# Routed expert tiles: a third row buffer, gathers ahead of the weight loads, tile widths set a tile early, and fifteen weight conversions moved from the shared down projection into tiles 0 to 2

**Trace summary.** One profiled execution on the slowest core, in us unless ns is written; L12 is line 12 of the kernel. 1 busy time (PEld: TensorE's weight loads), 2 busy tenths in 40 slices (PEclk: granted clock), 3 DMA queues, 4 the chain that ended last, 5 costly groups with the idle time before them and its releaser, 6 DMA issues.

```text
span 3604.7 us, 60543 instructions; the slowest of 8 cores (3531.6 to 3604.7 us)
## 1 busy us (share of the span) xinstructions
PE 3208.2 (89%) x26162; PEld 1724.4 (48%) x26237; DVE 996.3 (28%) x2248; ACT 1374.7 (38%) x1659; POOL 561.6 (16%) x681
## 2 busy tenths in 40 slices
PE   4889898999999989999997788898988879788996
PEld 2444444544544444444443333465566555565454
DVE  3423244344444344101111122222222122222111
ACT  3659899999999951000000000011111111111111
POOL 1000000000000000122000000222333232233121
PEclk8999999999999999999998998998989889898997
DMA  9787767767767556699676998548477574768744
GB/s 199 158 149 117 158 127 153 159 123 156 153 123 154 100 132 103 101 127 125 101 117 132 174 176 187 192 102 270 92 245 193 143 219 125 211 154 218 234 125 82
DMA packets 112841, 550.50 MB, mean 153 GB/s; under 512 B 30656, under 2 KB 31168, under 8 KB 74816
## 3 DMA queue, kind: packets, MB, share of 16 engines
q0 software_dynamic: 65488, 419.07, 58.1%
q1 hardware_dynamic: 47088, 127.57, 12.5%
HBM read 748.31 MB, written 252.28 MB: 278 GB/s over the span
## 4 chain that ended last, share of the span: by engine, by line
PE 72%; DMA 14%; issue 7%; ACT 4%; DVE 3%; POOL 0%; SPq 0%; POOLq 0%; ACTq 0%; DVEq 0%
PE psS L943 19%; PE psS L856 16%; PE psV L960 8%; PE psV L748 7%; PE psV L916 6%; PE psS L733 6%; PE psQ L781 4%; DMA x2s<-x_r 4%; DMA xg<-xn_r,tabs 3%; DMA wq_b<-wq 3%; ACT pb L1063 2%; PE psS L682 1%; PE psJ L766 1%; DMA wqr<-wq_b 1%; DMA sgu_sb<-sgu 1%
## 5 line engine op out<-in xcount | busy, mean ns | idle before, releaser
L1063 ACT ACTIVATE pb<-psS 128x1024 bf16<-128x1024 f32 x1024 | 961.1, 1064 | 51.2 <-PE psS L733 48.3
L943 PE MATMUL psS<-xgT,gu 128*128 128x0 bf16 x5280 | 667.5, 292 | 74.2 <-issue 74.0
L856 PE MATMUL psS<-xlnT,sgu_sb 128*128 128x512 bf16 x2816 | 613.0, 381 | 8.2 <-DMA sgu_sb<-sgu 6.3
L943 PEld LDWEIGHTS psS<-xgT,gu 128*128 128x128 bf16 x5280 | 477.5, 103 | 221.9 <-issue 56.9
L1096 ACT ACTIVATE sl<-psS 128x512 bf16<-128x512 f32 x165 | 98.4, 597 | 1020.7 <-PE psS L943 931.1
L733 PE MATMUL psS<-qT,kT 64*128 64x512 bf16 x2048 | 406.0, 393 | 49.2 <-ACT pb L1063 40.1
L856 PEld LDWEIGHTS psS<-xlnT,sgu_sb 128*128 128x128 bf16 x2816 | 276.1, 98 | 342.6 <-DMA sgu_sb<-sgu 6.8
L748 PE MATMUL psV<-va,pb 128*128 128x65 bf16 x8192 | 433.0, 195 | 2.4 <-DVE pvc L1199 1.2
L960 PE MATMUL psV<-wd,hT 128*128 128x0 bf16 x2640 | 413.2, 307 | 22.5 <-DVE ysb L1549 18.6
L748 PEld LDWEIGHTS psV<-va,pb 128*128 128x128 bf16 x8192 | 314.3, 98 | 242.5 <-issue 215.0
L916 PE MATMUL psV<-sdn,hA 128*128 128x512 bf16 x1344 | 309.5, 387 | 70.4 <-DVE osb L1523 69.6
(11 more groups left out here) (181 smaller groups left out, 1990.8 us busy)
## 6 DMA issues: line engine op xcount, KB each, us to landing
egu_b<-egu POOLq DMA_DIRECT2D x176, 512.0 KB
edn_b<-edn POOLq DMA_DIRECT2D x64, 704.0 KB
xb<-x SPq DMA_DIRECT2D x32, 1024.0 KB, 10.2
wqr<-wq_b SPq DMA_DIRECT2D x121, 256.0 KB, 5.2
sgu_sb<-sgu POOLq DMA_DIRECT2D x22, 1024.0 KB, 10.0
x_r<-xb SPq DMA_DIRECT2D x16, 1024.0 KB, 9.0
x2s<-x_r SPq DMA_DIRECT2D x64, 256.0 KB, 12.7
out<-osb SPq DMA_DIRECT2D x64, 256.0 KB, 13.5
```

What stands on the lines that cost most here:

```text
L856: ins = t.matmul(ps, sgu[:, o:o + P], xln(tb, kc, 0, 512), start=(kc == 0), stop=(kc == KC - 1))
L943: ins = t.matmul(psS[:, o:o + 512].shape_from_register(n_tok), gu(ic)[:, k:k + P], xgT[:, 512 * kc:512 * (kc + 1)].shape_from_register(n_tok),
L1063: own.mark(s.activation(pb[:, 1024 * (it % 3):1024 * (it % 3 + 1)], psS[:, 1024 * (it % 2):1024 * (it % 2 + 1)], AF.Exp, scale=SCALE), s_ex)
```

**Old kernel.**

| | before |
|---|---|
| median of 3 runs | 3613.1 us (3599.18 to 3888.72) |
| profiled execution | 3606.47 us, span 3604.7 us |
| spans of the 8 cores | 3531.6 to 3604.7 us |
| mean granted TensorE clock of the cores | 0.939 to 0.950 |
| PE busy | 3208.2 us (89%) |
| chain that ended last | PE 72%, DMA 14%, issue 7%, ACT 4%, DVE 3% |
| shared down product, 1921 to 2308 us | 387 us, PE busy 317.40, DMA share 0.88 |
| routed tiles | from 2308 us to the end |

**Reference program.**

```python
def _L0_ffn_ref(...):
    B, S, H, I, E, TOP_K, NS = (2, 2048, 2048, 1408, 8, 2, 2)
    x = hidden_states.reshape(-1, h)
    probs = softmax(x @ router_w.T)
    topk_w, topk_idx = jax.lax.top_k(probs, TOP_K)
    topk_w = topk_w / jnp.sum(topk_w, axis=-1, keepdims=True)
    combine = zeros((T, E)).at[arange(T)[:, None], topk_idx].add(topk_w)
    # for each expert e:
    #   moe_out += combine[:, e] * (silu(x @ gate_w[e]) * (x @ up_w[e]) @ down_w[e])
    shared = silu(x @ s_gate_w + s_gate_b) * (x @ s_up_w + s_up_b) @ s_down_w + s_down_b
    return moe_out + shared

x = x + attention(layernorm(x))
x = x + _L0_ffn_ref(layernorm(x), ...)
```

**Modification.** Four things. A third row buffer `xg2` is laid over the attention's memory matrix, so that three gathers of the next tile are issued ahead of its gate/up weight loads, and only the fourth behind them (before: two and two). The transposes of the fourth gather move from down chunk 1 to chunk 2. The width registers are doubled: each of a tile's five widths is loaded during the tile before (for tile 0 during the last quarter of the shared down product), one after every second gate/up group, where before all five were loaded at the start of the tile. The 15 conversions of the last expert are issued in tiles 0 to 2, five in each, one after every second gate/up weight load, and no longer during the shared down product; the wait for the last one stands ahead of the loads of tile 4. The loads of tiles 1 to 3 read the view of the weights that leaves out the last expert, as tile 0 did.

```diff
--- before.py
+++ after.py
@@ -103,7 +103,7 @@
 JB, JP = job_tables()
 
 
-TURN_AT = {(0, 0): 2, (0, 1): 3, (1, 0): 4, (1, 1): 5, (1, 2): 6, (1, 3): 7}
+TURN_AT = {(0, 0): 2, (0, 1): 3, (1, 0): 4, (1, 1): 5, (2, 2): 6, (2, 3): 7}
 
 SEQ = [(0, 0), (0, 1), (0, 2), (1, 0), (0, 3), (1, 1), (1, 2), (1, 3)] + [
     (c, tb) for c in range(2, SC) for tb in range(NB)]
@@ -158,6 +158,7 @@
     upper = per.sb("upper", [P, P], BF16)
     ones_bf = per.sb("ones_bf", [P, P], BF16)
     rout = per.sb("rout_sb", [P, KC * 8], BF16)
+    MEMN = per.off
     memn = per.sb("memn", [P, 4 * 514], BF16)
     mixw = per.sb("mixw_sb", [P, 1], F32)
     wmix = per.sb("wmix", [P, 1], F32)
@@ -264,6 +265,7 @@
     xg1 = dd.sb("xg1", [P, D], BF16)
     gu0 = dd.sb("gu0", [P, GUW], BF16)
     sl = dd.sb("sl", [P, 2 * 512], BF16)
+    xg2 = Region(nc, MEMN).sb("xg2", [P, D], BF16)
     gu3 = dd.sb("gu3", [P, 8 * GUW], BF16)
     wd12 = dd.sb("wd12", [P, 2 * PW], BF16)
     assert dd.off <= rt2i.off - 256, (dd.off - R1, rt2i.off - R1)
@@ -305,7 +307,7 @@
         return t[:, PW * o:PW * (o + 1)]
 
     def xg(q):
-        return xg1 if q % 2 else xg0
+        return (xg0, xg1, xg2)[q % 3]
 
     def vbank(b, i):
         return (1024, 1536, 0, 512)[i] if b == 0 else 1024 + 512 * (i % 2)
@@ -343,7 +345,7 @@
     s_sdb = sem("s_sdb")
     s_hot, s_gap, s_rexp, s_rt = sem("s_hot"), sem("s_gap"), sem("s_rexp"), sem("s_rt")
     s_tab, s_tabl = sem("s_tab"), sem("s_tabl")
-    s_xg = [sem(f"s_xgr{i}") for i in range(2)]
+    s_xg = [sem(f"s_xgr{i}") for i in range(3)]
     s_gu = [sem(f"s_guw{i}") for i in range(IC)]
     s_dn = [sem(f"s_dnw{i}") for i in range(DC)]
     s_xt, s_xtev = sem("s_xt"), sem("s_xtev")
@@ -567,7 +569,7 @@
             if j >= 1:
                 g.wait_ge(s_du, IC * (j - 1) + ic + 1)
             g.indirect_dma_start(
-                out=gu(ic), out_offset=None, in_=egu_b if j >= 1 else egu_b[0:P * IC * (NE - 1), :],
+                out=gu(ic), out_offset=None, in_=egu_b if j >= CH else egu_b[0:P * IC * (NE - 1), :],
                 in_offset=bass.IndirectOffsetOnAxis(ap=gidxG[:, IC * j + ic:IC * j + ic + 1], axis=0),
                 bounds_check=last_gu, oob_is_err=False).then_inc(s_gu[ic], 16)
 
@@ -576,17 +578,17 @@
             if j >= 1:
                 g.wait_ge(s_dd, DC * CH * (j - 1) + DC * (CH - 1) + dc + 1)
             g.indirect_dma_start(
-                out=wd(dc), out_offset=None, in_=edn_b if j >= 1 else edn_b[0:P * DC * (NE - 1), :],
+                out=wd(dc), out_offset=None, in_=edn_b if j >= CH else edn_b[0:P * DC * (NE - 1), :],
                 in_offset=bass.IndirectOffsetOnAxis(ap=gidxD[:, DC * j + dc:DC * j + dc + 1], axis=0),
                 bounds_check=last_dn, oob_is_err=False).then_inc(s_dn[dc], 16)
 
         def gather_x(q):
-            if q >= 2:
-                g.wait_ge(s_xt, 2 * (q - 1))
+            if q >= 3:
+                g.wait_ge(s_xt, 2 * (q - 2))
             g.indirect_dma_start(
                 out=xg(q)[:, :], out_offset=None, in_=xn_r,
                 in_offset=bass.IndirectOffsetOnAxis(ap=tabs[:, 2 * q:2 * q + 1].bitcast(U32), axis=0)
-            ).then_inc(s_xg[q % 2], 16)
+            ).then_inc(s_xg[q % 3], 16)
 
         def add_rows(q):
 
@@ -607,18 +609,16 @@
             g.wait_ge(s_xn[i], 16 * 8)
         gather_x(0)
         gather_x(1)
+        g.wait_ge(s_j, JP[("am", NB * NP - 1, 1)] + 1)
+        gather_x(2)
         load_gu(0, 0)
-        for i in range(NPC):
-            g.wait_ge(s_d, 3 * i + 1)
-            if i == 6:
-                g.dma_start(sdn0[:, :], sdn_d[2]).then_inc(s_sdn[0], 16)
-            if i == 11:
-                g.dma_start(sdn1[:, :], sdn_d[3]).then_inc(s_sdn[1], 16)
-            convert(LATE + i, True)
+        g.wait_ge(s_d, NT)
+        g.dma_start(sdn0[:, :], sdn_d[2]).then_inc(s_sdn[0], 16)
+        g.wait_ge(s_d, 2 * NT)
+        g.dma_start(sdn1[:, :], sdn_d[3]).then_inc(s_sdn[1], 16)
         g.wait_ge(s_d, 3 * NT)
         load_gu(0, 1)
         load_gu(0, 2)
-        gather_x(2)
         gather_x(3)
 
         g.wait_ge(s_d, 4 * NT)
@@ -630,22 +630,26 @@
             g.wait_ge(s_ost[i], 16 * NT)
         load_dn(0, 0)
         load_dn(0, 3)
-        for i in range(2):
-            g.wait_ge(s_cv[i], 16 * UNITS)
         for j in range(NJ):
             if j + 1 < NJ:
-                gather_x(CH * (j + 1))
-                gather_x(CH * (j + 1) + 1)
+                for c in range(CH - 1):
+                    gather_x(CH * (j + 1) + c)
+                if j + 1 == CH:
+                    for i in range(2):
+                        g.wait_ge(s_cv[i], 16 * UNITS)
                 for ic in range(IC):
                     load_gu(j + 1, ic)
-                gather_x(CH * (j + 1) + 2)
-                gather_x(CH * (j + 1) + 3)
+                    if j < 3 and ic % 2 == 1:
+                        convert(done, True)
+                        done += 1
+                gather_x(CH * (j + 1) + CH - 1)
             for c in range(CH - 1):
                 add_rows(CH * j + c)
             if j + 1 < NJ:
                 for dc in range(DC):
                     load_dn(j + 1, dc)
             add_rows(CH * j + CH - 1)
+        assert done == UNITS
 
 
     def tensor_prog(t):
@@ -889,6 +893,17 @@
 
         t.wait_ge(s_h, len(SEQ))
         t.wait_ge(s_pvc, 2 * NB * NP)
+        one = t.alloc_register("one")
+        t.reg_mov(one, 1)
+        width = t.alloc_register("width")
+        n_tok = [t.shape_register(i) for i in range(2)]
+        n_col = [[t.shape_register(2 + CH * i + c) for c in range(CH)] for i in range(2)]
+
+        def set_width(j, k):
+            t.reg_load(width, ntab[0:1, j:j + 1] if k == 0 else ntab[0:1, NJ + CH * j + k - 1:NJ + CH * j + k])
+            t.move_shape([n_tok[j % 2] if k == 0 else n_col[j % 2][k - 1]],
+                         [[(one, width), (one, one), (one, one), (one, one)]])
+
         def turn(n):
 
             q, h = n // 2, n % 2
@@ -896,7 +911,7 @@
                 t.wait_ge(s_xtev, n - 1)
             ps = psJ if h else psQ
             if h == 0:
-                t.wait_ge(s_xg[q % 2], 16 * (q // 2 + 1))
+                t.wait_ge(s_xg[q % 3], 16 * (q // 3 + 1))
             for i in range(8):
                 o = P * (8 * h + i)
                 ins = t.transpose(ps[:, 64 * i:64 * (i + 1)].bitcast(BF16), xg(q)[:, o:o + P], ident[:, :])
@@ -907,6 +922,10 @@
             dc, tt = d // NT, d % NT
             if dc == 3 and tt % 2 == 0:
                 turn(tt // 2)
+            if dc == 3 and tt % 2 == 1 and tt < 2 * (CH + 1):
+                if tt == 1:
+                    t.wait_ge(s_rt, 3)
+                set_width(0, tt // 2)
             if tt == 0:
                 t.wait_ge(s_sdn[dc % 2], 16 * (dc // 2 + 1))
             if d >= 2:
@@ -918,19 +937,6 @@
             ins.then_inc(s_d, 1)
 
 
-        one = t.alloc_register("one")
-        t.reg_mov(one, 1)
-        width = [t.alloc_register(f"width{i}") for i in range(1 + CH)]
-        n_tok = t.shape_register(0)
-        n_col = [t.shape_register(1 + c) for c in range(CH)]
-
-        def set_widths(j):
-            t.reg_load(width[0], ntab[0:1, j:j + 1])
-            t.move_shape([n_tok], [[(one, width[0]), (one, one), (one, one), (one, one)]])
-            for c in range(CH):
-                t.reg_load(width[1 + c], ntab[0:1, NJ + CH * j + c:NJ + CH * j + c + 1])
-                t.move_shape([n_col[c]], [[(one, width[1 + c]), (one, one), (one, one), (one, one)]])
-
         def gate_up(j, ic):
             n = IC * j + ic
             t.wait_ge(s_gu[ic], 16 * (j + 1))
@@ -940,8 +946,8 @@
                 o = 1024 * part + 512 * (n % 2)
                 for kc in range(KC):
                     k = D * part + P * kc
-                    ins = t.matmul(psS[:, o:o + 512].shape_from_register(n_tok), gu(ic)[:, k:k + P],
-                                   xgT[:, 512 * kc:512 * (kc + 1)].shape_from_register(n_tok),
+                    ins = t.matmul(psS[:, o:o + 512].shape_from_register(n_tok[j % 2]), gu(ic)[:, k:k + P],
+                                   xgT[:, 512 * kc:512 * (kc + 1)].shape_from_register(n_tok[j % 2]),
                                    start=(kc == 0), stop=(kc == KC - 1), skip_group_check=True)
                 ins.then_inc(s_dg if part == 0 else s_du, 1)
 
@@ -957,19 +963,19 @@
                 if c == 0 and dc == 0 and ic == IC - 1:
                     t.wait_ge(s_dh, IC * (j + 1))
                 o = 512 * ic + P * c
-                ins = t.matmul(psV[:, 512 * (dc % 2):512 * (dc % 2 + 1)].shape_from_register(n_col[c]),
-                               hT[:, o:o + P], wd(dc)[:, 512 * ic:512 * (ic + 1)].shape_from_register(n_col[c]),
+                ins = t.matmul(psV[:, 512 * (dc % 2):512 * (dc % 2 + 1)].shape_from_register(n_col[j % 2][c]),
+                               hT[:, o:o + P], wd(dc)[:, 512 * ic:512 * (ic + 1)].shape_from_register(n_col[j % 2][c]),
```

(4 more changed lines are left out.)

**Estimate beforehand.** TensorE was taken to set the end in both changed stages, its gaps being what can be won. 3613 - 35 (conversions) - 50 (gathers) - 25 (widths) + 70 (given back) = 3573 us, range 3520 to 3625.

**Outcome.** Change in run time: -0.55%.

| | before | after |
|---|---|---|
| profiled execution | 3606.47 us, span 3604.7 us | 3596.11 us, span 3594.3 us |
| spans of the 8 cores | 3531.6 to 3604.7 us | 3539.8 to 3594.3 us |
| PE busy, slowest core | 3208.2 us (89%) | 3193.1 us (89%) |
| shared down product, core 7 | 386.9 us | 328.7 us |
| tiles 0 to 2, core 7 | 280.1 us | 362.2 us |

The ratio of the times, after to before, is 0.9945 with a 95% interval of 0.992 to 0.997: about 20 us faster. Core 7 is the slowest core of both profiled executions. The stages in the table are measured from the first matmul of each, and the last one to the last matmul.

What follows compares the result with a forecast made beforehand.

Steps and rivals of the forecast that it cites:

- what the moved conversions cost in the routed tiles: Tiles 0 to 2: five conversions need 50 to 75 us, each waiting for the one before; about 70 us given back.
- losses of 20, 45 and 5 us: Tile 0: 20 us of stall; tile 1: fourth gather and tile 2's weights about 45 us late; tile 2: some 5 us.
- The term most in error: Tile 2, with five of the moved conversions: expected to lose some 5 us.
- The saving in the shared down product: Shared down product: conversions given half of TensorE's 69.6 us in four waits, so 35 us saved by moving them.
- GpSimd's waits between conversions: Tiles 0 to 2: GpSimd stands in them between weight loads; the fourth gather and the stores of the rows stand behind.
- the forecast of 45 us for tile 1: Tile 1: short, 11 MB for tile 2 interleaved with conversions; its fourth gather and tile 2's weights about 45 us late.
- The three large weight loads: Shared down product: shared-weight loads that stay, sharing the DMA engines with the x2s row loads and the conversions.
- The gathers: Routed tiles: third gather issued ahead of the weight loads is there in time; 10.8 us each in five tiles, 50 us.
- The widths: Tile starts: loading widths cost 29.7 us; spread among queued matmuls, most of it hides, 25 us.

**Why the prediction had the direction right and the gain twice too high.**

The prediction gave 3573 us, a gain of 40; the kernel gained about 20 (ratio 0.9945, 0.992 to 0.997). The direction was right. The term that failed is what the moved conversions cost in the routed tiles: it was given 70 us, and it measured 96 on the slowest core.

**Main cause.** Fifteen weight conversions went from the shared down product into the first three routed tiles. There the DMA engines now have more work than the tiles were long before, and the gathers of token rows that TensorE needs stand on the same queue behind the conversions. Moved alone, the conversions make the kernel some 47 us slower (3651 us in two executions, against a median of 3604). The changed kernel with the conversions back in their old place takes 3531 and 3541 us, against 3589 to 3606 us of before: about 64 us faster. The change keeps 20 of these 64.

**The step that failed.** The prediction gave tiles 0, 1 and 2 losses of 20, 45 and 5 us, 70 in all. Measured on the slowest core against the changed kernel with the conversions in their old place, they lost 17, 55 and 25 us, 96 together (265.7 to 362.2 us), and 91 of the 96 are TensorE waiting for gathered rows (0.7 to 92.0 us). On the other cores these tiles lost 86 to 136 us. The term most in error is tile 2: it got 5 us without a reason, but four of its five conversions are of down weights, 1.4 MB each where the others are 1 MB, and its fourth gather, behind all five, made TensorE wait 23.1 us. For the tiles behind them the prediction had no term. There the slowest core lost 13 us more (950.4 to 963.2 us in tiles 3 to 14).

**Luck in the total.** The saving in the shared down product was put too low by about as much, 35 us where 58 were measured. So for the move as a whole the prediction said 70 - 35 = 35 us of loss, and the runs say 44 (the 64 less the 20) to 47 (moved alone). Two errors of over 20 us nearly cancel there. Of the 20 us that the forecast missed, about half are what is left of them, and about half are the gathers and widths, 75 us forecast and 64 measured together.

**What a sum of DMA work would have said.** The DMA engines of core 7 are busy 168 us in tiles 0 to 2 before and 301 us after, so the fifteen conversions bring 133 us of work, 9 us each. The tiles had 280 - 168 = 112 us of idle DMA time. An estimate from this: the three tiles can hardly take under 301 us. That is a floor, 35 us above the 265.7 that they need without the conversions; on core 1, with 303 us of DMA work and 220.7 us needed, it is 82 us. It shows that the work does not fit, and it goes with the eight cores being nearly alike now, 345 to 362 us, where the widths of their tiles had made it 224 to 280. It does not give the 96 us by itself: the rest comes from what stands behind what. In three kernels that issue the same conversions in tiles 0 to 2 in different ways, these tiles had 291 to 312 us of DMA work, so a conversion's price is not one fixed number. All eight cores convert at the same time; whether one core alone would need as long for a conversion was not tried.

**GpSimd's waits, or the queue.** The prediction gave GpSimd's waits between conversions as the cause: GpSimd stands, and the fourth gather and the stores stand behind it. With these waits taken away the fourth gather of tile 1 went out 23 us after the first instead of 79, and TensorE waited for it 57.5 us instead of 55.5. That the forecast of 45 us for tile 1 came near the 55 measured is therefore luck in part: the delay is there without the waits. Tiles 0 to 2 came down from 362 to 343 us, with the DMA engines busy 0.91 of the time, so the waits were worth about 19 us on that core and 4 to 22 over the eight. The place in the queue does matter. With the conversions put behind the fourth gather and without waits, the wait for gathered rows fell from 92.0 to 10.7 us, but TensorE waited 86.8 us for output buffers whose result stores were now behind the conversions, and the kernel was as slow as before (0.9988, 0.9942 to 1.0035). The Trainium skill says on its page "DMA: Bandwidth & Descriptors", section "Two DMAs through the same engine are not ordered", that within one queue of a DMA engine the descriptors start in order. The traces fit this: what stood behind the conversions came late, the gather in one order (57.5 us of waiting in tile 1) and the stores in the other (86.8 us in the three tiles). How short the three tiles could be with the conversions spread better, or over more tiles, was not tried.

**The shared down product: right, and undersized.** The prediction gave half of 69.6 us to the conversions, 35 us. The stage went from 386.9 to 328.7 us, 58 us less; TensorE's waits in it went from four with 69.6 us to one with 19.4, the granted clock from 0.91 to 0.97. The three large weight loads, which were to keep their half, cost at most that one wait. A further 9 us on the slowest core lie ahead of this stage, where nothing was changed; on the eight cores its start lies up to 14 us earlier or 13 later than before, so they are not counted as an effect.

**The gathers: right, a little oversized.** 50 us were forecast for five waits "of 10.8 us each", but 10.8 us was the longest of the six that came to 54.0; the five in tiles 3 to 14 were 43.5 us. The gathers alone gave 41 us (0.9885, 0.9838 to 0.9932), and the waits in tiles 3 to 14 of core 7 fell from 43.5 to 4.4 us. The forecast looked at one core. On core 0 they fell from 75.8 only to 43.5 us, with the fourth gather still issued behind eleven weight loads.

**The widths: right in total.** 25 us were forecast, and the widths alone gave 30 (0.9916, 0.9888 to 0.9943). Not all of it hid, as is told below. And where the gathers stay late it does not all count: with the widths alone core 1 waited 117.5 us for gathered rows in tiles 3 to 14, where it had waited 65.0, and these tiles took as long as before.

**The parts and the whole.** The parts alone give 41 + 30 - 47 = 24 us, near the 20 measured, so there is no large effect between them on the time of the slowest core.

**What to carry to other kernels.**

Before work is moved from one stage to another, add up its busy time on the DMA queue that carries it, and set it against the idle time of the new stage on every core, not against the gaps of one engine on one core. This gives a floor for the loss (here 35 us on one core, 82 on another), and no more: next ask what the running stage needs from the same queue behind the moved work. Changing the order may only pick another victim. When a change has several parts, run them singly: here good parts carried a bad one, and the whole looked like a small gain.

**What the runs showed of the hardware.**

In the gate/up groups of cores 4 to 7, TensorE at times issues one matmul every 0.84 us and more with no wait that the profile can name. In the changed kernel (timeline of TensorE in tile 5):

```profile
2783.79 0.27 PE L949 MATMUL psS<-xgT,gu 128*128 128x0 bf16 x1 [0.21 <-issue]
2784.63 0.27 PE L949 MATMUL psS<-xgT,gu 128*128 128x0 bf16 x1 [0.58 <-issue]
2785.51 0.27 PE L949 MATMUL psS<-xgT,gu 128*128 128x0 bf16 x1 [0.61 <-issue]
```

In tiles 3 to 14 of core 7 such gaps sum to 21.3 us before, 23.4 with the gathers alone, 48.9 with the widths alone and 67.6 in the changed kernel. They are larger wherever the width loads stand inside the groups. Cores 0 to 3 have under 4 us of them in these four kernels, and up to 17 us on one core where the conversions did not wait. In such stretches the other engines are seen waiting for something "remote": in the one above ScalarE for 12.8 us and VectorE for 11.6. What holds the instructions back, and why it is mostly one die, was not tried and stays open. The granted clock is lower there too: the gate/up groups of core 7's tile 4 have 0.94 before and 0.88 after, and take 50.4 us where they took 43.5.
